# The extra maximum entry between the two halves of the scores, and tail entries read before a denominator

## The edit

In a chunk's third step the entry after the first now stands between the scores of the two query halves, on TensorE and, correspondingly, ahead of the exponential of the first half on ScalarE and ahead of the first denominator on VectorE. The last of the three entries takes the place after both scores halves; nothing stands between the two weighted products any more. In the fourth step VectorE reads a tail entry before it adds the second half's denominator. The numbers of operations and their shapes stay as they were.

```diff
@@ entries_at
-    return ((None, 8 * b, None), (8 * b + 1, 8 * b + 2, None), (8 * b + 3, 8 * b + 4, 8 * b + 5),
+    return ((None, 8 * b, None), (8 * b + 1, 8 * b + 2, None), (8 * b + 3, 8 * b + 5, 8 * b + 4),
             (8 * b + 6, 8 * b + 7, None))[i]
@@ aux_order
+            entry(p + 1, third)
             entry(p + 1, second)
-            entry(p + 1, third)
@@ TensorE
                             scores(p, 2 * t + 2 + h)
                         elif p + 1 < PAIRS:
                             scores(p + 1, h)
+                        if h == 0:
+                            find_max(p + 1, third)
                     find_max(p + 1, second)
                     weighted(p, 2 * t)
-                    find_max(p + 1, third)
@@ ScalarE
+                    keep_rise(p + 1, third)
                     for h in range(HALVES):
                         if t < TILES:
                             exp(p, 2 * t + 2 + h)
...
                         if h == 0:
                             keep_rise(p + 1, second)
-                    keep_rise(p + 1, third)
@@ VectorE
                     larger(p + 1, first)
+                    larger(p + 1, third)
                     gather(p, 2 * t)
...
                     larger(p + 1, second)
+                    work = side_work(p, t)
+                    if work is not None and work[0] == "tail":
+                        reduce_last(p + 1, work[2])
                     gather(p, 2 * t + 1)
                     if t == 4 * CHUNKS and p + 1 < PAIRS:
                         shift_by(p + 1)
-                    larger(p + 1, third)
-                    work = side_work(p, t)
                     if work is not None:
-                        if work[0] == "tail":
-                            reduce_last(p + 1, work[2])
```

## What the kernel has to compute

```python
q = (xn @ w_q).reshape(B, SQ, NUM_HEADS, DIM_HEAD)
kv = context @ w_kv
...
scores = jnp.einsum('bqhd,bkhd->bhqk', q * SCALE, k)
attn = jax.nn.softmax(scores, axis=-1)
out = jnp.einsum('bhqk,bkhd->bqhd', attn, v).reshape(B, SQ, INNER)
out = out @ w_out + b_out
return out * jnp.tanh(gate[0])
```

## Baseline

| what | value |
| --- | --- |
| median of 3 runs | 2542.11 us (2539.94 to 2542.33) |
| the profiled execution's own time | 2540.7 us |
| its span in the profile | 2538.7 us |
| TensorE busy | 2377.9 us, 94% |
| TensorE weight loads busy | 1238.0 us, 49% |
| VectorE busy | 1803.9 us, 71% |
| ScalarE busy | 1483.1 us, 58% |
| GpSimd busy | 1058.3 us, 42% |
| mean granted TensorE clock | 0.97 of full speed |

### Its profile

The page is one execution under the profiler, slowest core; times in us unless marked ns, Lnnn a source line. Parts: engine busy times, 40 slices in busy tenths (PEclk is TensorE's granted clock), DMA queues, the critical chain, the costliest instruction groups (busy, mean ns, idle before and its releaser), DMA issues. The chain is left out here.

```text
span 2538.7 us, 37457 instructions
## 1 busy us (share of the span) xinstructions
PE 2377.9 (94%) x12584; PEld 1238.0 (49%) x12584; DVE 1803.9 (71%) x2926; ACT 1483.1 (58%) x2007; POOL 1058.3 (42%) x925
## 2 busy tenths in 40 slices
PE   5899896799999999999999999999999999999996
PEld 3566596233544444444444444444444444444444
DVE  7533424786787787787787787878787878786563
ACT  0234232244777677767766776777676767765551
POOL 0000013400544554555454455445554545456880
PEclk7899898899999999999999999999999999999998
DMA  1000111244000000000000000000000000000002
GB/s 66 0 0 0 43 35 36 100 175 152 13 14 16 15 25 14 16 16 23 13 16 13 26 14 16 22 18 12 18 22 17 11 18 22 18 11 26 22 7 83
DMA packets 81742, 74.88 MB, mean 29 GB/s; under 512 B 4856, under 2 KB 65048, under 8 KB 81184
## 3 DMA queue, kind: packets, MB, share of 16 engines
q1 hardware_dynamic: 81568, 72.67, 8.6%
HBM read 41.71 MB, written 30.95 MB: 29 GB/s over the span
## 5 line engine op out<-in xcount | busy, mean ns | idle before, releaser
L1105 POOL TENSOR_TENSOR den<-den,p_ring 128x416 f32<-128x416 f32 (+1 forms) x800 | 970.7, 1216 | 846.8 <-ACT p_ring L1266 846.8
L1266 ACT ACTIVATE p_ring<-banks_d 128x1024 f32<-128x1024 f32 (+1 forms) x816 | 827.6, 1022 | 140.5 <-PE banks_d L1126 112.0
L1374 DVE TENSOR_TENSOR den<-den,p_ring 128x608 f32<-128x608 f32 (+1 forms) x800 | 852.6, 1071 | 40.6 <-ACT p_ring L1266 36.2
L1140 PE MATMUL banks_d<-p_ring,v 128*64 128x512 f32 (+1 forms) x3264 | 828.1, 611 | 0.0
L1350 DVE CUSTOM_DVE_ANT_0 rise<-banks_d,rise 128x512 f32<-128x512 f32 x672 | 462.3, 688 | 258.9 <-PE banks_d L1163 258.1
L1276 ACT ACTIVATE rise<-banks_d 128x512 f32<-128x512 f32 x672 | 401.7, 598 | 258.1 <-PE banks_d L1163 258.1
L1126 PE MATMUL banks_d<-q,kk 64*128 64x512 f32 x3264 | 540.2, 403 | 0.0
L1126 PEld LDWEIGHTS banks_d<-q,kk 64*128 64x128 f32 x3264 | 310.6, 186 | 89.4 <-ACT p_ring L1266 28.4
L1140 PEld LDWEIGHTS banks_d<-p_ring,v 128*64 128x64 f32 (+1 forms) x3264 | 183.2, 135 | 325.3 <-issue 240.3
L1163 PE MATMUL banks_d<-ahead,q 64*128 64x512 f32 x1344 | 308.3, 442 | 28.8 <-DVE maxbuf L1350 21.0
L1126 PE MATMUL banks_d<-q,kl 64*128 64x512 f32 x1632 | 334.2, 393 | 0.0
(11 more groups left out here) (219 smaller groups left out, 1863.6 us busy)
## 6 DMA issues: line engine op xcount, KB each, us to landing
v_scratch<-v_stage SPq DMA_DIRECT2D x100, 256.0 KB, 2.0
v<-v_scratch SPq DMA_DIRECT2D x96, 256.0 KB
o_scratch<-o_raw SPq DMA_DIRECT2D x8, 512.0 KB, 4.0
o_all<-o_scratch SPq DMA_DIRECT2D x8, 512.0 KB, 7.8
up<-in_c_fc SPq DMA_DIRECT2D x8, 256.0 KB, 2.7
down<-in_c_proj SPq DMA_DIRECT2D x8, 256.0 KB, 3.1
ctxT<-in_ctxT SPq DMA_DIRECT2D x1, 1602.0 KB, 11.9
ctxT<-in_ctxT SPq DMA_DIRECT2D x1, 1600.0 KB, 8.4
```

The source lines that it names most:

```text
L1105: pool.tensor_tensor(acc, acc, new, ALU.add).then_inc(den_pool, 1)
L1140: last = pe.matmul(o_banks[rows, h, :], v[0:keys, ci % VRING, t % 4, rows], p_ring[0:keys, G % RING, head * BANK:(head + 1) * BANK], start ...
L1266: act.activation(p_ring[0:keys, G % RING, :].rearrange("p (b n) -> p b n", b=2), s_banks[0:keys, 2 * h:2 * h + 2, :], ACT.Exp, scale=scale ...
L1374: dve.tensor_tensor(acc, acc, new, ALU.add).then_inc(den_vector, 1)
```

## Forecast, written ahead of the run

TensorE's program order, 94% busy with gaps waiting for the two auxiliary banks, was taken as the bound. Plus 22 us (third quarters) and minus 17 us (tails) summed to plus 4 to 5 us: 2546 us, range 2529 to 2562.

## Measured

The kernel now needs 0.78% more time.

The changed kernel took 2561.66 us (median of 6 runs, 2555.75 to 2563.1) against 2540.93 us for the kernel before on the same chip: 20.7 us slower, a ratio of 1.0078 with a 95% interval of 1.0065 to 1.0091.

What follows compares the result with a forecast made beforehand.

Steps and rivals of the forecast that it cites:

- The sum: Over the eight pairs: plus 22 us for third quarters and minus 17 us for tails, together plus 4 to 5 us.
- 0.26 us and plus 22 us: Chunk's third quarter: two new TensorE waits of 0.39 us, about 5.07 us instead of 4.81, 84 times.
- way to the slower side: Delayed key split costs 0.2 us, two new waits carry 0.05 us more per chunk: 2557 us; slower by over 0.2%: 0.35.
- the exponentials, moved back by over a microsecond: ScalarE's exponentials in the third quarter move back over a microsecond, but are consumed only a quarter later.
- The term for the tail: Tail read before the denominator: the next keys' 0.36 us wait goes, 0.05 given back; 56 times 0.31, minus 17 us.
- the postponed denominator gives back perhaps 0.05 us by delaying the key split: Behind the early tail read, VectorE's later denominator delays the key split, costing perhaps 0.05 us of the 0.36 gained.

## Looking back

### Why the prediction was right in its range and wrong in its sum

The forecast was 2546 us, within 2529 to 2562. Measured were 2561.66 us, 20.7 us above the kernel before and 0.3 us inside the range's upper edge. The outcome, slower by over 0.2%, had a chance of 0.35. That the range held is luck: two of the six runs lay above 2562 us, and some 9 us of the loss come from half clock and from outside the pairs' steps, which the forecast did not name. The sum, plus 4 to 5 us, did not hold.

The main cause of the loss is the third step of each chunk, which has three entries. For an entry TensorE fills both auxiliary banks with scores of the next pair, and VectorE and ScalarE must both read them before the next fill. From one fill to the next this takes 1.38 us, while the fill and one half of the scores take only 0.99 us. Putting the extra entry between the halves therefore makes TensorE wait twice, in place of one shorter wait and a second break between the weighted products. The step's mean went from 4.817 to 5.089 us, 84 times: plus 22.8 us. With the new order alone the kernel took 2566.33 us, 23.6 us above the kernel before. The forecast had 0.26 us and plus 22 us for it: mechanism and size were right. (Its own terms add up to a step of 5.10 us where it wrote 5.07, and its way to the slower side to about 2559 us where it wrote 2557; neither changes the reading.) So was the claim that the exponentials, moved back by over a microsecond, hold nothing up: the next fourth step without a tail still took 3.92 us (median).

The term for the tail (the entry for the last 260 keys, now read ahead of a denominator), minus 17 us, was right in kind and came out at minus 12: its gain was larger than forecast, and so was what it gave back. Forecast were 0.36 us gained and 0.05 given back, 56 times. The step that reads the tail early fell from 4.821 to 4.382 us, 0.44 us, minus 24.6 us. Alone the earlier read made the kernel 12.1 us faster (2530.56 us).

The step that failed is "the postponed denominator gives back perhaps 0.05 us by delaying the key split" (the split is VectorE's subtraction that TensorE's scores with new keys wait for). Where a full chunk's keys follow it holds: 0.05 us. It fails in two places that were not priced, and these took back 10.5 us. With the short last chunk, whose keys come sooner, the step grew by 0.36 us (2.5 us in all). At the end of each pair the next pair's scores wait for the split of its first keys, and VectorE, about 0.5 us late by the postponed denominator, began its next one behind GpSimd's additions instead of ahead of them: 1.65 us instead of 0.78, and TensorE waited 1.20 us. The last two steps of a pair typically took 10.79 us for 9.55, plus 8.0 us over seven pairs. With the split moved ahead of that denominator the wait vanished and the kernel took 2546.47 us, 3.8 us above the kernel before. With only each pair's last tail read as late as before the 1.20 us wait also vanished (2555.3 us, 12.6 above). The forecast's way to the slower side named the delayed split, but at 0.2 us.

Part of the rest fits TensorE's clock. Between 640 and 2330 us the changed kernel ran 23.9 us at half clock and the kernel before 13.6, which costs about 5 us; outside the pairs' steps the profile is 3.9 us longer. Neither was forecast. The new order alone (plus 23.6 us) and the earlier read alone (minus 12.1) add up to plus 11.5 us, the two together measured 20.7. In the profiles, from the first entry to the end of the seventh pair, they add up to 11.5 us and the two together take 15.9. Half clock is higher in the profile of both together than in that of either part (10.2 and 13.7 us between 640 and 2330 us) and could make up these 4.4 us; the remaining difference of the medians lies outside that stretch or between executions. Each profile is one execution, so this is argued, not shown, and why the half clock came stays open.

### What to carry to other kernels

A buffer that two engines must read before it is refilled has a round trip. Compare it with the work that stands between two fills: less work than the round trip is a wait, however well the order looks filled. When a read is moved ahead on a shared engine, follow what it pushes back to every consumer, above all at the irregular places (a short chunk, the turn from one group to the next), where the same delay cost 1.2 us while elsewhere it cost 0.05.

### What the runs showed of the hardware

At a pair's end, a late start of the next pair's scores cost more than TensorE's wait in one run, and the clock went with it. With only the key split moved behind a denominator, in the kernel before, TensorE waited 1.44 us at six of seven turns from pair to pair, 10.2 us more in all. From the first entry to the end of the seventh pair its profile was 18.4 us longer, with 34.1 us at half clock where the kernel before had 13.6. That the wait brings the half clock is not shown. Over the seven kernels half clock followed 15 of the 21 turns with a wait of 1.2 us or more, and 14 of the 28 with at most 1.0 us; with the tail's read alone, every turn waited 1.20 us or more and the profile had 13.7 us at half clock, no more than before; without the 1.20 us wait the changed kernel had 6.8 us at half clock with the split moved ahead and 17.1 with the last tails read late. Which turns are hit stays open.

The denominators on VectorE, with two inputs from SBUF, took 0.78 or 1.65 us for the same work at the turn, and at all 35 turns read this went with which engine began first. In the kernel before, with the new order alone, and in the changed kernel with the last tails read late, VectorE began 0.16 to 0.18 us ahead of GpSimd's additions at 18 turns and took 0.78 us at each. At the other three turns of these kernels, and at all 14 turns of the changed kernel and of the tail's read alone, it began 0.06 to 0.52 us behind them and took 1.65 us. The Trainium skill, "SBUF — State Buffer", section "Who interferes with whom", says that a VectorE instruction with two SBUF inputs contends with a GpSimd instruction that reads SBUF, and that the order of issue decides which of the two is held up. The trace agrees: in the changed kernel VectorE's addition began 0.29 us behind GpSimd's, and took 0.87 us longer than the 0.78 us of the kernel before.
